# Two norms written as one scale, eight projections at the start of attention, ternary weights by VectorE

**Trace summary.** How to read it: one execution, slowest core, us unless ns; L and a number is a source line. 1 busy time by engine, 2 the same in 40 slices (tenths; PEclk the granted TensorE clock), 3 DMA queues, 4 the chain that set the end, 5 groups by cost and what they waited for, 6 DMA issues and landing times. The chain is left out here.

```text
span 2109.2 us, 55361 instructions
## 1 busy us (share of the span) xinstructions
PE 1950.0 (92%) x21382; PEld 1182.9 (56%) x21382; DVE 1247.0 (59%) x3158; ACT 930.1 (44%) x1985; POOL 1585.6 (75%) x1803
## 2 busy tenths in 40 slices
PE   2599999999999999999999999999969898999998
PEld 1256666666666666666666666666634444444443
DVE  8568757757765774776587477657626662221221
ACT  3245555555555555555555555555631211111110
POOL 5479999999999999999999999999943441221211
PEclk9889999999999999999999999999989999999999
DMA  5332234224223322322432232332245530000000
GB/s 173 130 77 47 46 67 66 46 60 74 47 47 69 74 44 50 72 47 48 79 68 45 47 74 42 52 77 52 37 145 199 206 109 1 10 10 20 5 15 21
DMA packets 301573, 137.05 MB, mean 65 GB/s; under 512 B 248208, under 2 KB 285328, under 8 KB 299792
## 3 DMA queue, kind: packets, MB, share of 16 engines
q1 hardware_dynamic: 301328, 133.69, 27.1%
HBM read 49.74 MB, written 25.17 MB: 36 GB/s over the span
## 5 line engine op out<-in xcount | busy, mean ns | idle before, releaser
L818 POOL TENSOR_TENSOR pl<-p 128x512 f16<-128x512 f32 (+3 forms) x1280 | 1136.7, 916 | 51.1 <-ACT p L671 50.3
L671 ACT ACTIVATE p<-a_ps 128x512 f32<-128x512 f32 (+3 forms) x1280 | 672.8, 532 | 630.9 <-PE a_ps L604 393.7
L741 DVE TENSOR_REDUCE mpart<-a_ps 128x1 f32<-128x512 f32 x768 | 518.2, 687 | 139.5 <-PE a_ps L588 133.5
L620 PE MATMUL a_ps<-v,p 128*128 128x65 f16 x4352 | 528.4, 193 | 30.0 <-POOL pl L818 25.4
L622 PE MATMUL a_ps<-v,p 128*128 128x64 f16 x4352 | 531.0, 194 | 0.0
L624 PE MATMUL a_ps<-v,pl 128*128 128x65 f16 x4352 | 528.0, 192 | 0.0
L620 PEld LDWEIGHTS a_ps<-v,p 128*128 128x128 bf16 x4352 | 412.3, 97 | 149.5 <-ACT p L671 39.2
L588 PE MATMUL a_ps<-k_hl,q_hh 128*128 128x512 f16 (+3 forms) x1280 | 440.2, 349 | 32.2 <-issue 8.9
L622 PEld LDWEIGHTS a_ps<-v,p 128*128 128x128 bf16 x4352 | 406.2, 98 | 99.6
L604 PE MATMUL a_ps<-q_lm,k_h 128*128 128x512 f16 (+3 forms) x1280 | 445.4, 348 | 0.0
L603 PE MATMUL a_ps<-q_hh,k_hl 128*128 128x512 f16 (+3 forms) x1280 | 444.6, 347 | 0.0
(11 more groups left out here) (97 smaller groups left out, 2443.3 us busy)
## 6 DMA issues: line engine op xcount, KB each, us to landing
attn_scratch<-o_turn SPq DMA_DIRECT2D x64, 256.0 KB, 3.0
p_att<-attn_scratch SPq DMA_DIRECT2D x32, 512.0 KB, 4.4
raw<-ffn_t SPq DMA_DIRECT2D x12, 1024.0 KB, 4.9
wraw<-w_in_t SPq DMA_DIRECT2D x8, 768.0 KB, 5.4
resid_scratch<-xin SPq DMA_DIRECT2D x4, 1024.0 KB, 4.3
raw<-w_out_t SPq DMA_DIRECT2D x1, 4096.0 KB, 14.6
x<-resid_scratch SPq DMA_DIRECT2D x4, 1024.0 KB, 7.7
out<-x SPq DMA_DIRECT2D x16, 256.0 KB, 2.0
```

What stands on the lines that cost most here:

```text
L620: nc.tensor.matmul(o, weights, v[:, par, j, 0:VU], start=(j == 0 and t == 0), stop=False, skip_group_check=True)
L671: nc.scalar.activation(p32[:, i % RING, r * P:CHUNK], sbank(i)[:, r * P:CHUNK], ACT.Exp, scale=SCALE).then_inc(exp_done, 1)
L741: nc.vector.reduce_max(mpart[:, u % 2, t, kk:kk + 1], bank, AX.X).then_inc(maxs_used, 1)
L818: nc.gpsimd.tensor_tensor(pl[:, i % RING, cols], p32[:, i % RING, cols], p_high[:, i % RING, cols], ALU.subtract).then_inc(low_ready, 1)
```

**Starting point.**

| | us |
|---|---|
| median of three runs | 2113.49 |
| profiled execution, its own time | 2111.11 |
| its span in the trace | 2109.2 |
| TensorE matmul busy | 1950.0 (92%) |
| VectorE busy | 1247.0 (59%) |
| ScalarE busy | 930.1 (44%) |
| GpSimd busy | 1585.6 (75%) |

**Computes.**

```python
def layernorm(x, eps=1e-5):                      # no weight
    m, v = x.mean(-1), x.var(-1)
    return (x - m) / sqrt(v + eps)

def attn(x):                                     # x is 1 x 2048 x 512
    y = x * rsqrt(mean(x * x) + 1e-6) * rms_w    # RMS norm, weight of 512 numbers
    y = y @ w_in.T                               # 32 query heads of 64, 8 key and 8 value heads of 64
    q, k, v = split(y); q, k = rope(q), rope(k)
    o = causal_softmax(q @ k.T / 8) @ v          # 4 query heads to one key head: 8 groups
    return x + o @ w_out.T

def ternary(w):
    s = mean(abs(w)) + 1e-8
    return clip(round(w / s), -1, 1) * s

def ffn(x):                                      # 2048 wide inside
    return (silu(x @ ternary(W_up).T) * (x @ ternary(W_gate).T)) @ ternary(W_down).T

x = x + attn(layernorm(x))
x = x + ffn(layernorm(x))
```

**Change tried.** The layer norm and the RMS norm are both a factor per token, so they are computed as one: (x - mean) times (v (1 + 1e-6) + 1e-11) to the power -1/2. The RMS weight multiplies the input weights' rows when these are split into high and low parts. The residual x + layernorm(x) is one ScalarE activation with a scale and a bias per token. The first weight split runs in `normalise`; its input tile now lives in `raw`, so the output weights are loaded into `raw` in group 1 of attention. The opening of attention has eight projections in a row, then two empty slots, then all the maxima. On GpSimd a slot's low part goes ahead of its rotary sum. In `output_projection` VectorE makes the ternary weights alone, with two operations: below, and (raw > limit) - below.

```diff
@@ normalise
-        rmsw = sb("rmsw", [P, D], F32)
-        xin = sb("xin", [P, TT, D], F32)
...
+            for c in range(1, NCH):
+                sp.dma_start(xin[:, tiles(c), :], x_v[:, tiles(c), :]).then_inc(x_in[c], 16)
+            for to, source in ahead[1:3]:
+                sp.dma_start(to, source).then_inc(w_in, 16)
+            for to, source in ahead[3:]:
                 sp.dma_start(to, source).then_inc(ahead_in, 16)
             for b in range(NCH):
                 sp.wait_ge(z_ready, TPC * (b + 1))
                 sp.dma_start(r_v[:, tiles(b), :], xin[:, tiles(b), :]).then_inc(z_out, 16)
-            sp.wait_ge(z_out, 16 * NCH)
...
-                for t in range(TPC):
-                    nc.vector.tensor_scalar(ln[:, b % 2, t, :], xin[:, b * TPC + t, :], mv[:, b % 2, t, 0:1],
-                                            rstd[:, b % 2, t:t + 1], ALU.subtract, ALU.mult).then_inc(ln_ready, 1)
...
+                var = mv[:, b % 2, :, 1:2]
+                nc.vector.tensor_scalar(veps[:, b % 2, 0].unsqueeze(2), var, 1.0 + RMS_EPS, RMS_EPS * LN_EPS, ALU.mult, ALU.add)
+                nc.vector.tensor_scalar(veps[:, b % 2, 1].unsqueeze(2), var, LN_EPS, None, ALU.add).then_inc(var_ready, 1)
+
+            def scaled(b):
+                dve.wait_ge(inv_ready, b + 1)
                 for t in range(TPC):
                     if b:
                         dve.wait_ge(yt_ready, TPC * (b - 1) + t + 1)
-                    nc.vector.scalar_tensor_tensor(y[:, t, :], ln[:, b % 2, t, :], rrms[:, b % 2, t:t + 1], rmsw[:, :],
-                                                   ALU.mult, ALU.mult).then_inc(y_ready, 1)
+                    nc.vector.tensor_scalar(y[:, t, :], xin[:, b * TPC + t, :], mv[:, b % 2, t, 0:1], inv[:, b % 2, 0, t:t + 1],
+                                            ALU.subtract, ALU.mult).then_inc(y_ready, 1)
...
+                nc.vector.tensor_scalar(zcoef[:, b % 2, 0].unsqueeze(2), rstd, 1.0, None, ALU.add)
+                nc.vector.scalar_tensor_tensor(zcoef[:, b % 2, 1].unsqueeze(2), mean, -1.0, rstd, ALU.mult, ALU.mult)\
+                    .then_inc(z_coef, 1)
+
+            statistics(0)
+            for b in range(NCH):
+                scaled(b)
                 if b < NCH - 1:
-                    layer_norm(b + 1)
+                    statistics(b + 1)
...
+                if b == 1:
+                    dve.wait_ge(w_in, 32)
+                    nc.vector.tensor_scalar(wscale[:, :], wscale[:, :], W_SCALE, None, ALU.mult).then_inc(scale_ready, 1)
+            for kt in range(KT):
+                dve.wait_ge(w_high, kt + 1)
+                nc.vector.scalar_tensor_tensor(wl[:, kt, :], wraw[:, kt, :], wscale[:, kt:kt + 1], wh[:, kt, :], ALU.mult,
+                                               ALU.subtract)
...
-                    nc.gpsimd.tensor_tensor(xin[:, n, :], xin[:, n, :], ln[:, b % 2, t, :], ALU.add).then_inc(z_ready, 1)
...
-                    nc.scalar.activation(sq[:, n % 2, :], ln[:, b % 2, t, :], ACT.Square,
-                                         accum_out=ssq[:, b % 2, t:t + 1]).then_inc(ssq_ready, 1)
...
+                nc.gpsimd.tensor_tensor(inv[:, b % 2], veps[:, b % 2], mhalf[:, :, :], ALU.pow).then_inc(inv_ready, 1)
+
+        @block.scalar
+        def _(act):
+            def residual(b):
+                act.wait_ge(z_coef, b + 1)
                 for t in range(TPC):
                     n = b * TPC + t
+                    nc.scalar.activation(xin[:, n, :], xin[:, n, :], ACT.Identity, scale=zcoef[:, b % 2, 0, t:t + 1],
+                                         bias=zcoef[:, b % 2, 1, t:t + 1]).then_inc(z_ready, 1)
...
                 if b < NCH - 1:
-                    squares(b + 1)
+                    residual(b)
+                else:
+                    act.wait_ge(scale_ready, 1)
+                    for kt in range(KT):
+                        nc.scalar.activation(wh[:, kt, :], wraw[:, kt, :], ACT.Copy, scale=wscale[:, kt:kt + 1]).then_inc(w_high, 1)
+                    residual(b)
@@ opening
-    idle = [(None, None, [])] * QK_LOW_LAG
-    out = [(None, ("proj", 0, t), []) for t in range(TPC)] + idle
-    out += [(None, ("proj", 0, TPC + i), [(0, 0, i)]) for i in range(KEY_TILES[0])]
-    out += [(None, None, [(0, u, i)]) for u in range(1, HG) for i in range(KEY_TILES[u])]
+    out = [(None, ("proj", 0, t), []) for t in range(2 * TPC)] + [(None, None, [])] * 2
+    out += [(None, None, [(0, u, i)]) for u in range(HG) for i in range(KEY_TILES[u])]
@@ attention
-            sp.dma_start(raw.rearrange("p (k n) -> p k n", n=D), w_out_t.rearrange("(k p) n -> p k n", p=P))\
-                .then_inc(w_out_in, 16)
...
             query_high(0, 0, 0, 0)
             keys(0, 0, 0, 0)
-            query_high(0, 0, 1, 0)
-            query_low(0, 0, 0, 0)
-            for h in range(2, HG):
+            for h in range(1, HG):
                 query_high(0, 0, h, 0)
-            query_low(0, 0, 1, 0)
-            for h in range(2, HG):
+            for h in range(HG):
                 if ("lm", 0, h, 1) in TRANSFERS:
                     query_low(0, 0, h, 0)
...
+                if g == 1:
+                    sp.wait_ge(z_out, 16 * NCH)
+                    sp.dma_start(raw.rearrange("p (k n) -> p k n", n=D), w_out_t.rearrange("(k p) n -> p k n", p=P))\
+                        .then_inc(w_out_in, 16)
...
-                if part is OPENING:
-                    for kt in range(KT):
-                        weights_high(0, kt)
...
-                if part is OPENING:
-                    for kt in range(KT):
-                        weights_low(0, kt)
...
+                    if job := slot(part, n - QK_LOW_LAG)[1]:
+                        qk_low_part(*job[1:])
                     if job := slot(part, n - SUM_LAG)[1]:
                         rope_sum(*job[1:])
-                    if job := slot(part, n - QK_LOW_LAG)[1]:
-                        qk_low_part(*job[1:])
@@ output_projection
-                dve.wait_ge(tern_ready, n + 1)
-                nc.vector.tensor_scalar(below[:, r % 2, :], raw_h(r), limit(1), None, ALU.is_lt)
-                compared = nc.vector.tensor_scalar(tern_h(c, r), raw_h(r), limit(0), None, ALU.is_gt)
-                compared.then_inc(raw_used, 1)
+                dve.wait_ge(raw_used, 2 * NQ - 1 + n)
+                nc.vector.tensor_scalar(below[:, r % 2, :], raw_h(r), limit(1), None, ALU.is_lt).then_inc(below_ready, 1)
+                dve.wait_ge(below_ready, n + 1)
+                nc.vector.scalar_tensor_tensor(tern_h(c, r), raw_h(r), limit(0), below[:, r % 2, :], ALU.is_gt,
+                                               ALU.subtract).then_inc(raw_used, 1)
...
-                            nc.gpsimd.tensor_tensor(tern_h(c, r), tern_h(c, r), below[:, r % 2, :], ALU.subtract)\
-                                .then_inc(tern_ready, 1)
```

More of the change, by code:

```diff
@@ L45, with normalise @@
 LEAST = 3e37
-def normalise(nc, x, rms_w, resid_dram, yh, yl, ident, ahead):
+def normalise(nc, x, resid_dram, xin, yh, yl, wraw, wh, wl, wscale, ident, ahead, z_out):
     x_v = x[0].rearrange("(n p) d -> p n d", p=P)
@@ L59, in normalise @@
         sem = lambda name: ctx.enter_context(nc.semaphore(name))
-        rmsw = sb("rmsw", [P, D], F32)
-        xin = sb("xin", [P, TT, D], F32)
         stats = sb("n_stats", [P, 2, TPC, 6], F32)
         mv = sb("n_mv", [P, 2, TPC, 2], F32)
[L64 to L71, removed]
+        veps = sb("n_veps", [P, 2, 2, TPC], F32)
+        inv = sb("n_inv", [P, 2, 2, TPC], F32)
+        zcoef = sb("n_zcoef", [P, 2, 2, TPC], F32)
+        mhalf = sb("n_mhalf", [P, 2, TPC], F32)
         y = sb("n_y", [P, TPC, D], F32)
@@ L74, in normalise @@
         ident_in = sem("n_ident_in")
-        rmsw_in = sem("n_rmsw_in")
+        w_in = sem("n_w_in")
         x_in = [sem(f"n_x_in{i}") for i in range(NCH)]
@@ L82, in normalise @@
         var_ready = sem("n_var_ready")
-        rstd_ready = sem("n_rstd_ready")
-        ln_ready = sem("n_ln_ready")
+        inv_ready = sem("n_inv_ready")
+        z_coef = sem("n_z_coef")
         z_ready = sem("n_z_ready")
-        ssq_ready = sem("n_ssq_ready")
-        ms_ready = sem("n_ms_ready")
-        rrms_ready = sem("n_rrms_ready")
         y_ready = sem("n_y_ready")
@@ L92, in normalise @@
         lo_ready = sem("n_lo_ready")
-        z_out = sem("n_z_out")
+        scale_ready = sem("n_scale_ready")
+        w_high = sem("n_w_high")
         block = ctx.enter_context(nc.Block())
@@ L98, in _ @@
         def _(sp):
[L99 to L102, removed]
-                    for t in range(TPC):
[L104 to L108, removed]
+            for t in range(TPC):
+                sp.dma_start(xin[:, t, :], x_v[:, t, :]).then_inc(x_first[t], 16)
+            sp.dma_start(ident[:, :], ahead[0][1]).then_inc(ident_in, 16)
+            for c in range(1, NCH):
[3 more added lines that the diff above has]
+            for to, source in ahead[3:]:
```

(62 more changed lines are left out.)

**Effect.** Run time went down by 1.8%.

The changed kernel takes 2073.89 us (2073.07 to 2075.07, four runs) beside 2113.11 us for the kernel before (2112.05 to 2114.05, four runs): a ratio of 0.9816, 95% interval 0.9801 to 0.9831, or 39.2 us less. That is faster by 1.8%. The forecast was 2076.5 us, within 2064 to 2091. The profiled execution took 2073.2 us, with a span of 2071.1 us, 38.1 us less than before.

A forecast was written before the change was run, and what follows sets the result against it. VectorE was taken to set the pace in the norms while TensorE waits. The terms -24 + 1 - 7 - 11 + 4 = -37 us gave 2076.5 us, range 2064 to 2091.

The forecast's parts named there:

- The norms: Norms before attention: one VectorE pass and GpSimd's adds go, 6 us less in each of three chunks, first transposes 6 us earlier, -24 us.
- its four terms: VectorE's time for a chunk in the norms: 2.5 us statistics, 0.6 small ones, 2.0 scaling, 2.5 low parts.
- The weight split ahead of the barrier: End of the norms: the split moves before the barrier, where ScalarE's split and last residual add 3.6 us: +1 us.
- The opening: Attention's opening: first maximum some 6 us later after the first projection, then pieces run without projections between them, -7 us.
- The output projection: Output projection: one compare falls from 2.61 to about 1.2 us without GpSimd, fused with the subtraction; -11 us.
- most of the waits go: -11 us: Output projection: most of TensorE's 14.8 us in six waits for a layer norm queued behind compares goes.
- The load of the output weights: Attention: the 4 MB load, 14.6 us to landing, moves ahead of transposes with about 6 us of slack, +4 us.
- The strongest way to slower: Norms' gain capped at 8 us, opening loses 8, norm waits stay, load stalls attention 14.6: 2128 us; slower has chance 0.02.

**Why the prediction was right, and which of its terms were mis-sized.**

The main cause of the 39.2 us is that GpSimd's adds and subtractions no longer run beside VectorE's scalings and compares, which took up to three and a half times as long beside them, together with one VectorE pass less, in the two stages where TensorE waited for VectorE. The norms end 25.4 us earlier and the output projection is 17.1 us shorter; the opening of attention gives 4.9 us, and one DMA takes 7.2 us back.

- **The norms (forecast 23 us, measured 25.4).** The forecast said that VectorE sets the pace there, that one pass and the slowing by GpSimd's adds go, and that a chunk falls from 13.8 to about 7.8 us (its four terms add up to 7.6); it fell to 7.4. With a second pass put back alone the kernel took 2083.89 us, 10.0 more than the 2073.89 of the changed kernel; with pass and adds put back 2093.09 us, 19.2 more. So the pass is 10 us and the adds' slowing, where these kernels had it, 9 us of the 25.4. The last 6 us are more of the slowing: VectorE spent 34.2 us on its two passes in the kernel before, 27.0 us with both put back and 7.6 us on the one pass of the changed kernel, because before, the adds met the weighted scaling too, and in the last chunk all of it (6.72 us where the pass took 2.49 us without adds). So of the 26.6 us that VectorE saves in these passes, 16.6 are the slowing. The step was right, but it read the 3.76 us as a scaling beside the adds, where only one tile of four met them, and it did not see the 6.72 us. The weight split ahead of the barrier was forecast to cost 1 us; from the last high part on ScalarE to the first projection it is 8.0 us after and 7.2 before.
- **The opening (forecast 7 us, measured 4.9).** That the first maximum would come some 6 us later after the first projection, and the maxima then run faster, was right: it came 6.8 us later, and the way from there to the steady steps fell from 33.4 to 21.8 us. With the old opening put back, its order of transposes and of GpSimd's work included, the kernel took 2080.47 us, 6.6 more.
- **The output projection (forecast 11 us, measured 17.1): mis-sized.** The mechanism was as forecast: with GpSimd's subtraction put back the kernel took 2092.26 us, 18.4 more, and the second compare 2.61 us again in place of 1.28 for the fused one. The term that was off is "most of the waits go: -11 us". The matmuls' waits for the layer norm fell from 19.3 to 6.1 us in the stage, that is 13.2 us, and the term left out the clock: behind a wait the following matmuls took 0.63 us in place of 0.38, at 1.2 GHz, and with the waits the matmuls' busy time fell by 3.9 us.
- **The load of the output weights (forecast 4 us lost, measured 7.2): mis-sized too.** It delayed the query transposes behind it beyond their slack, as the forecast had it, and TensorE waited 5.2 us once. The term left out that the matmuls behind the wait run at a granted clock of 0.50, which makes the other 2 us. With the same 4 MB in four loads of 1 MB in four groups the kernel took 2066.93 us, 7.0 less.
- **The total** came within 2.6 us of the forecast because the errors of +2.4, -2.1, +6.1 and -3.2 us partly cancel, which is luck; another 2 us of lead were lost in small steps through attention and the feed-forward, which no run followed up. The strongest way to slower did not come about: the chain through TensorE and ScalarE did not cap the norms, whose chunks followed each other every 7.4 us with VectorE busy.

For the slowing itself the Trainium skill, "GPSIMD Engine Reference", Key points, names the rule: GpSimd shares its SBUF interfaces with VectorE and contends with VectorE operations that run in a mode with two ports or read two SBUF inputs. The traces agree. The fp32 scaling of 128x512 from SBUF took 1.91 us for four tiles alone and 5.14 us beside adds; the pass with two SBUF inputs took 2.49 us alone and 6.72 us beside them; the low part, which reads PSUM and one SBUF tile, took 2.47 us beside adds and 2.48 us without. That the scaling runs in a mode with two ports is not shown: no row names the mode.

For the load, the Trainium skill, "DMA: Bandwidth & Descriptors", Queues, rings and completion order, says that each DMA engine takes the descriptors of a queue in order; the trace agrees, as the load landed at 275.7 us and the transposes issued behind it at 260.30, 268.43 and 271.90 us landed one behind the other from 276.1 to 277.1 us. The first of them needed 15.8 us from issue to landing, where such a transpose mostly needs 2.4 us.

**What to carry to other kernels.**

Where VectorE sets the pace, look at how long one of its operations takes with GpSimd at rest and beside it: here 1.91 against 5.14 us for a scaling of four tiles, and 0.75 against 2.61 us for a compare. A mean over rows that only partly overlap GpSimd's hides this; take the rows that do. Work handed to GpSimd to relieve VectorE can cost VectorE more than doing it there, or on ScalarE. Price TensorE's waits over the whole stage, and add the matmuls that then run at half the clock. A large load that is moved into a busy stage is best cut so that each piece lands within the slack of the small transfers behind it.

**What the runs showed of the hardware beyond what was expected.**

- VectorE's slowed operations end a short time behind GpSimd's. The compare that took 2.61 us ended at 1604.67 us, 0.55 us after the subtraction that GpSimd had begun before it (1601.66 + 2.46), though the compare takes 0.75 us alone; the four weighted scalings of 6.72 us ended 0.55 us after GpSimd's four adds. With adds of 4.57 us the four plain scalings took 4.25 us, with adds of 5.46 us 5.14 us: the length of GpSimd's operation sets theirs. That looks like an operation that waits until the other engine's is over, and not like two that share; how many times slower it becomes then depends on what GpSimd does beside it.
- The power costs GpSimd by the element: one per partition took 0.55 us, four 1.02 us, eight 1.65 us.
- Adding a tile to itself took GpSimd 4.57 us for four tiles beside VectorE's scaling, adding two different tiles 5.46 us.
